# First attention with the probabilities as matmul weights, a rounded output projection of two pairs and the mask on VectorE; gated layer with its weights split by column halves

## The chip, the core and the metric

The program runs on one NeuronCore of a Trainium2 chip. Five engines work side by side, each through its own instructions in order: PE (TensorE, matmuls), ACT (ScalarE), DVE (VectorE), POOL (GpSimd) and SP (SyncE, which issues DMAs here). They wait for each other by semaphores. The metric is the device time of one execution in microseconds; less is better. Times of one kernel agree within 0.1% here (1783.04 to 1784.0 us).

## What is computed

Two transformer-like layers over 32 samples of 64 tokens with 256 features. The change touches two stages of the first layer. The first is a conditioned attention with 16 heads of 64:

```python
y = x @ weight[subject_id].T + bias[subject_id]          # _L0_cond_ref, one weight per sample
qkv = y @ wqkv; q, k = rope(q), rope(k); q = q / 8
logits = q @ k.T + causal                                # 0 or -1e10
x = x + (softmax(logits) @ v).reshape(b, s, 1024) @ wo   # _L0_attn_ref
```

The second is a gated feed-forward layer with one of 5 experts per sample and one shared set of weights (256 to 1024 to 256), whose two results are mixed later:

```python
def _gated_ffn(x, wi0, wi1, wo):
    return (gelu(x @ wi0) * (x @ wi1)) @ wo
```

## The kernel before, in words

**Rounded passes.** A value is split into a high part, rounded to a type that TensorE multiplies in one pass, and a low part, the remainder. `mm3` multiplies high by high, high by low and low by high: three one-pass matmuls in place of one exact fp32 matmul, which the trace shows as two records.

**First attention** (`attention0`). Two samples (128 tokens) are a pair; there are 16. `steps` writes out step -1 to 17 one after the other. Step i projects pair i, finishes the softmax and the context of pair i-1, does the output projection of pair i-2 and conditions pair i+1. On PE a step is: `project` of chunks 0 and 1, `out_project(i-2)`, chunks 2 and 3, `qk_transposed` 0 and 1, `probs_transposed(i-1)`, chunks 4 and 5, `condition(i+1)`, `qk_transposed` 2 and 3, `context(i-1)`, then `scores(i)`, which begin with a matmul of the identity with the mask. Chunks 0 to 3 are q and k, chunks 4 and 5 are v. `project` alternates between two banks of the matmul result memory, so chunk c+2 needs chunk c to have been read: DVE reads q and k in `rotate` (two operations a chunk), POOL adds the two (`added`), and PE transposes the sum. DVE opens a step with `softmax(i-1)` (maximum and subtraction, twice), then rotates chunks 0 and 1, sums the exponentials, takes the reciprocal, adds the output projection of pair i-2 to xT and rotates chunks 2 and 3. POOL multiplies the exponentials by the reciprocal, and `probs_transposed` waits for that. The order is the order of the code; a wait holds all that stands behind it on its engine. The first attention is written out in full; `route`, a row of small DVE operations that sorts the samples by expert, stands in step 0.

**Gated layer** (`gated_ffn`). 11 blocks of 256 tokens with the weights of an expert, then 8 with the shared ones: 19 units of 8 hidden tiles (`f`). PE does `up(f)` (12 matmuls) and `down(f-2)` (6 matmuls). Per tile ACT does the gelu and rounds, DVE multiplies (`hf`) and takes the low part (`hl`). The next unit's weights are prepared within this unit in six pieces (halves of w0, w1 and w2): ACT rounds (`hi`), POOL takes the low parts of w0 and w1 (`lo`), DVE those of w2. POOL also gathers the next tokens and takes their low part (`xgl`).

Of the kernel before, what the change touches and what calls it, by code (L numbers as in the profile page):

```python
# [7 lines left out]
F32 = mybir.dt.float32  # L8
# [7 lines left out]
P = 128  # L16
# [63 lines left out]
def build_program(nc, io, out):  # L80
    ctx = ExitStack()
    with ctx:
# [27 lines left out]
        oh_sub = sb("oh_sub", [E0, B])  # L110
# [8 lines left out]
        with ExitStack() as c:  # L119
            with ExitStack() as c2:  # L120
# [3 lines left out]
                attention0(nc, io, banks, sb, sem, xT, ident, mask, cols, samp, samp_i, oh_sub, oh_lora,  # L124
# [35 lines left out]
def attention0(nc, io, banks, sb0, sem, xT, ident, mask, cols, samp, samp_i, oh_sub, oh_lora,  # L160
               oh_lang10, slot_sample, block_expert, b_ws, b_w):

    with ExitStack() as c:
        def sb(name, shape, dt=F32):
# [6 lines left out]
        wo = sb("wo", [P, QF // P, D])  # L171
        rope = sb("rope", [P, 4, HD0])
        btab = sb("btab", [E0, D])
        biasT = sb("biasT", [P, KT, B])
        wsub = [sb(f"wsub{k}", [P, 2, KT, D]) for k in range(2)]
        yT = [sb(f"yT_{part}", [P, KT, P], F32R) for part in ("hi", "lo")]
# [6 lines left out]
        ident_r = sb("ident_r", [P, P], F32R)  # L183
        mask_r = sb("mask_r", [P, 8, S], F32R)
        sc = sb("sc", [P, 2, 8, S])
# [5 lines left out]
        ctxT = sb("ctxT", [P, QF // P, P])  # L191

        NS = BLOCKS * SLOTS
        same = ctxT[0:1, :, :].rearrange("p k n -> p (k n)").rearrange("p (a b) -> p a b", b=B)
        hit = prT[0:1, :, :].rearrange("p h n -> p (h n)")[:, 0:NS // 2 * B].rearrange("p (q b) -> p q b", b=B)

        rt = {n: sb("rt_" + n, [1, *s]) for n, s in dict(
            es=(E2, B), j8=(E2, B // SLOTS), ee=(E2, E2), ll=(B, B), q=(BLOCKS * SLOTS,),
            sm=(BLOCKS * SLOTS, B), em=(BLOCKS * SLOTS,),
            kk=(BLOCKS,)).items()}  # L200
# [21 lines left out]
        a_zero, a_tab, a_bias_ready, a_bias, a_routed, a_slots = (sem(n) for n in (  # L222
            "a_zeroed", "a_tables", "a_bias_ready", "a_bias_copied", "a_routed", "a_slots_found"))
        a_const, a_cond, a_yt = (sem(n) for n in ("a_mask_rounded", "a_cond_ready", "a_y_lo"))
# [4 lines left out]
        a_tp_ready, a_tp, a_c_ready, a_c, a_o_ready, a_o = (sem(n) for n in (  # L229
            "a_trp_ready", "a_trp_copied", "a_ctx_ready", "a_ctx_copied", "a_out_ready", "a_out_added"))  # L230
# [16 lines left out]
        with nc.Block() as block:  # L247
            @block.sync
            def _(sp):
                sp.dma_start(samp_i[:, :, :], io["idx"].partition_broadcast(P)).then_inc(a_small, 16)  # L250
                for dst, name in ((ident, "ident"), (cols, "cols"), (btab, "c0_bias"), (mask, "mask0")):
                    sp.dma_start(dst[:, :], io[name]).then_inc(a_small, 16)
# [3 lines left out]
                sp.wait_ge(a_small, 96)  # L256
# [5 lines left out]
                for p in range(PAIRS):  # L262
                    wait(sp, a_cond, p - 1)
                    for s in range(2):
                        e = sp.value_load(samp_i[0:1, 0, p * 2 + s:p * 2 + s + 1], min_val=0, max_val=E0 - 1)
                        sp.dma_start(wsub[p % 2][:, s, :, :], io["c0_wT"][bass.ds(e, 1), :, :].rearrange(
                            "e (k p) o -> p (e k) o", p=P)).then_inc(a_w[p % 2], 16)
                    if p == 0:
                        for ch in range(4):
                            load_w(ch)  # L270
                    if p == 1:
# [3 lines left out]
                        sp.dma_start(wo[:, :, :], io["a0_wo"].rearrange("(k p) n -> p k n", p=P)).then_inc(a_wo, 16)  # L275
                        for n in rt:
                            sp.dma_start(rt[n][:], io["rt_" + n]).then_inc(a_route, 16)

                sp.wait_ge(a_slots, 1)
                sp.wait_ge(a_wlo, 4)  # L280
                sp.wait_ge(a_wvlo, 2)
# [4 lines left out]
            def _(pool):  # L286
                pool.memset(kpad[:, :, :, :], 0.0).then_inc(a_zero, 1)
                for t in vb:
                    pool.memset(t[:, :, :, :, :], 0.0).then_inc(a_zero, 1)
# [29 lines left out]
            def _(pe):  # L319

                pe.wait_ge(a_tab, 2)
                for k in range(KT):
                    mm = pe.matmul(banks[7][:, k * B:(k + 1) * B], btab[:, k * P:(k + 1) * P], oh_sub[:, :],
                                   start=True, stop=True)
                mm.then_inc(a_bias_ready, 1)
# [22 lines left out]
                def qk_transposed(i, f):  # L348
                    pe.wait_ge(a_add, 4 * i + f + 1)
                    if f < 2:  # L350
                        wait(pe, a_tq, 4 * (i - 1) + f + 3)
                        if f == 0:
                            wait(pe, a_o, i - 1)
# [7 lines left out]
                def out_project(p):  # L361
                    if p == 0:
                        pe.wait_ge(a_wo, 16)
                    pe.wait_ge(a_c, 2 * p + 2)
                    wait(pe, a_o, p)
                    wait(pe, a_tq, min(4 * (p + 1) + 4, 4 * PAIRS))
                    for o in range(KT):
                        for k in range(QF // P):
                            mm = pe.matmul(banks[6][:, o * P:(o + 1) * P], wo[:, k, o * P:(o + 1) * P],
                                           ctxT[:, k, :], start=k == 0, stop=k == QF // P - 1)  # L370
                    mm.then_inc(a_o_ready, 1)

                def probs_transposed(p):
                    pe.wait_ge(a_p, p + 1)
                    for f in range(2):
                        wait(pe, a_c, 2 * (p - 1) + f + 1)
# [5 lines left out]
                def condition(p):  # L382
                    pe.wait_ge(a_x, 16 if p < XA // P else 32)
                    pe.wait_ge(a_w[p % 2], 32 * (p // 2 + 1))
                    wait(pe, a_s, 2 * (p - 2) + 1)
                    for s in range(2):
                        at = slice(p * P + S * s, p * P + S * s + S)
                        for o in range(KT):
                            for k in range(KT):
                                mm = pe.matmul(banks[4][:, o * P + S * s:o * P + S * s + S],  # L390
                                               wsub[p % 2][:, s, k, o * P:(o + 1) * P], xT[:, k, at],
                                               start=k == 0, stop=k == KT - 1)
                    mm.then_inc(a_cond, 1)

                def context(p, g):
                    pe.wait_ge(a_tp, 2 * p + g + 1)
                    pe.wait_ge(a_v, 2 * p + 2)
                    for j in range(4):
                        for s in range(2):
                            mm = pe.matmul(banks[3 * g][:, j * P + S * s:j * P + S * s + S],  # L400
                                           vb[p % 2][:, s, 4 * g + j, :, :], prT[:, 4 * g + j, half(s)],
                                           start=True, stop=True)
                    mm.then_inc(a_c_ready, 1)

                def scores(p):
                    if p == 0:
                        pe.wait_ge(a_const, 2)
                    for j in range(2):
                        if j == 0 and on(p + 1):
                            pe.wait_ge(a_yt, p + 2)  # L410
                        wait(pe, a_s, 2 * (p - 1) + j + 1)
                        pe.matmul(banks[4 + j][:, :], ident_r[:, :], mask_r[:, :, :], start=True, stop=False)
                    for j in range(2):
                        pe.wait_ge(a_tq, 4 * p + j + 3)
                        for t in range(4):
                            for s in range(2):
                                mm = pe.matmul(banks[4 + j][half(s), t * P:(t + 1) * P], qT[:, 4 * j + t, half(s)],
                                               kpad[:, 4 * j + t, :, half(s)], start=False, stop=t == 3)
                        mm.then_inc(a_s_ready, 1)

                def step(i):
                    if on(i):
                        project(i, 0)
                        project(i, 1)
                    if on(i - 2):
                        out_project(i - 2)
                    if on(i):
                        project(i, 2)
                        project(i, 3)
                        qk_transposed(i, 0)  # L430
# [1880 lines left out]
```

## Time and profile before

| what | us |
|---|---|
| median of 3 runs (lowest, highest) | 1783.09 (1783.04, 1784.0) |
| the profiled execution's own time | 1782.65 |
| its span, first to last instruction | 1780.9 |
| PE busy in the span | 1651.0 (93%) |
| DVE, ACT, POOL busy in the span | 1048.8, 679.8, 609.9 |

The profile is of one execution. Busy time of PE counts each matmul until its result is out, so back-to-back matmuls overlap. PEclk is the TensorE clock granted, as a share of 2.4 GHz (0.5 is 1.2 GHz). A timeline row merges equal instructions that follow each other.

### The profile page before, as it was taken

What the parts mean: (1) busy time and instruction counts of PE and PEld (TensorE: products, weight loads), DVE (VectorE), ACT (ScalarE), POOL (GpSimd) and SP (SyncE); (2) the same over time, 40 slices, a digit from 0 to 9 for tenths busy, and PEclk for the clock granted to TensorE, in tenths of its full rate; (3) what the DMA queues carried; (4) which work ended last, traced back from release to release, by engine and by line L of the source; (5) the groups of instructions that cost most, each with busy time, mean ns of one, the idle gap of its engine ahead of it and who ended that gap; (6) DMA issues with size and microseconds to landing.
All of it is one profiled execution on the core that took longest, in us unless ns stands there. A gap on an engine that the chain in (4) does not pass through costs nothing. (4 is left out here: it accounts for less than half of the span.)

```text
span 1780.9 us, 31095 instructions
## 1 busy us (share of the span) xinstructions
PE 1651.0 (93%) x11392; PEld 1444.8 (81%) x11392; DVE 1048.8 (59%) x1827; ACT 679.8 (38%) x1346; POOL 609.9 (34%) x448
## 2 busy tenths in 40 slices
PE   4999999996999999967999999999999899989987
PEld 3899999986888899954888888888888678878776
DVE  5444444436777754346677777777767622256735
ACT  3444444435555633322332332323322321123354
POOL 3333333316666721133443434424423300022223
PEclk8999999988999999978999999999999699999988
DMA  5000000204544500011100101100000300022001
GB/s 195 20 25 25 24 25 25 78 1 145 165 163 148 170 1 1 0 36 37 36 5 33 36 1 36 35 0 35 0 0 0 109 1 0 1 56 52 2 1 48
DMA packets 58629, 78.83 MB, mean 44 GB/s; under 512 B 13697, under 2 KB 47858, under 8 KB 58526
## 3 DMA queue, kind: packets, MB, share of 16 engines
q1 hardware_dynamic: 58526, 77.45, 13.6%
q8 instruction: 65, 1.06, 0.3%
q14 instruction: 38, 0.31, 0.1%
HBM read 75.34 MB, written 2.10 MB: 43 GB/s over the span
## 5 line engine op out<-in xcount | busy, mean ns | idle before, releaser
L1203 POOL TENSOR_TENSOR m_af<-m_gu,m_sg 128x512 f32<-128x512 f32 x128 | 165.5, 1293 | 359.7 <-DVE m_gu L1298 359.7
L654 PE MATMUL bank<-h_hi,mw0h 128*128 128x512 f32 x512 | 201.6, 394 | 0.0
L655 PE MATMUL bank<-h_lo,mw0h 128*128 128x512 f32 x512 | 200.8, 392 | 0.0
L656 PE MATMUL bank<-h_hi,mw0l 128*128 128x512 f32 x512 | 200.4, 391 | 0.0
L1217 ACT ACTIVATE ah<-m_af 128x512 fp32r<-128x512 f32 x128 | 80.9, 632 | 267.9 <-POOL m_af L1203 267.9
L296 POOL TENSOR_TENSOR qk<-rc,rs 128x512 f32<-128x512 f32 x64 | 81.2, 1280 | 249.5 <-DVE rs L594 248.4
L654 PE MATMUL bank<-mw1h,ah 128*128 128x256 f32 x512 | 148.6, 290 | 16.0 <-DVE al L1303 15.8
L1288 DVE TENSOR_SCALAR m_ga<-bank,gub 128x512 f32<-128x512 f32 x128 | 96.0, 750 | 110.4 <-PE bank L656 102.5
L656 PE MATMUL bank<-mw1h,al 128*128 128x256 f32 x512 | 145.5, 284 | 0.0
L655 PE MATMUL bank<-mw1l,ah 128*128 128x256 f32 x512 | 144.9, 283 | 0.0
L890 DVE TENSOR_TENSOR hf<-bank,ge 128x256 f32<-128x256 f32 x152 | 64.6, 425 | 128.6 <-ACT ge L828 125.2
L1303 DVE TENSOR_TENSOR al<-m_af,ah 128x512 fp32r<-128x512 f32 x128 | 112.7, 880 | 35.5 <-ACT ah L1217 35.3
L857 DVE TENSOR_TENSOR hl<-hf,hh 128x256 fp32r<-128x256 f32 x152 | 130.2, 856 | 0.1
L828 ACT ACTIVATE ge<-bank 128x256 f32<-128x256 f32 x152 | 58.4, 384 | 186.7 <-PE bank L656 186.7
L654 PEld LDWEIGHTS bank<-mw1h,ah 128*128 128x128 f32 x512 | 97.5, 190 | 29.9 <-issue 20.8
L1227 ACT ACTIVATE m_sg<-m_ga 128x512 f32<-128x512 f32 x128 | 79.9, 624 | 109.8 <-DVE m_up L1291 109.8
L656 PEld LDWEIGHTS bank<-h_hi,mw0l 128*128 128x128 f32 x512 | 96.7, 189 | 20.7
L654 PEld LDWEIGHTS bank<-h_hi,mw0h 128*128 128x128 f32 x512 | 96.7, 189 | 19.8 <-DVE m_up L1291 1.3
L655 PEld LDWEIGHTS bank<-h_lo,mw0h 128*128 128x128 f32 x512 | 96.9, 189 | 17.9
L654 PE MATMUL bank<-xgh,w0h 128*128 128x256 f32 x304 | 88.4, 291 | 20.6 <-DVE xgl L903 11.5
L655 PEld LDWEIGHTS bank<-mw1l,ah 128*128 128x128 f32 x512 | 98.1, 192 | 1.5
L654 PE MATMUL bank<-hh,w2h 128*128 128x256 f32 x304 | 90.3, 297 | 8.8 <-issue 3.2
(320 smaller groups left out, 4483.1 us busy)
## 6 DMA issues: line engine op xcount, KB each, us to landing
w0s<-in_c_Wi SPq DMA_DIRECT2D x11, 1024.0 KB, 4.9
w1s<-in_c_Wi SPq DMA_DIRECT2D x11, 1024.0 KB, 4.8
w2s<-in_c_Wo SPq DMA_DIRECT2D x11, 1024.0 KB, 5.5
wsub<-in_c_wT SPq DMA_DIRECT2D x32, 256.0 KB, 3.0
wgs<-in_m_guT SPq DMA_DIRECT2D x8, 1024.0 KB, 4.9
wds<-in_m_dnT SPq DMA_DIRECT2D x8, 512.0 KB, 3.4
f_w<-in_f_w SPq DMA_DIRECT2D x64, 64.0 KB
outT<-xT SPq DMA_DIRECT2D x8, 256.0 KB, 2.2
```

Source lines behind the costliest of these rows:

```text
L296: pool.tensor_tensor(qk[:, ch * 512:(ch + 1) * 512], rc[ch % 2][:, :], rs[ch % 2][:, :], ALU.add).then_inc(a_add, 1)
L654: pe.matmul(out, w[0], x[0], start=start, stop=False)
L655: pe.matmul(out, w[0], x[1], start=False, stop=False)
L656: return pe.matmul(out, w[1], x[0], start=False, stop=stop)
L828: act.activation(ge[f % 2][:, :], banks[f % 2][:, 0:SW], ACT.Gelu_apprx_tanh).then_inc(b_ge, 1)
L857: dve.tensor_tensor(hl[f % 2][:, :], hf[f % 2][:, :], hh[f % 2][:, :].bitcast(F32), ALU.subtract).then_inc(b_hl, 1)
L890: dve.tensor_tensor(hf[f % 2][:, :], banks[2 + f % 2][:, 0:SW], ge[f % 2][:, :], ALU.mult).then_inc(b_hf, 1)
L1203: pool.tensor_tensor(af[j % 2][:, :], gu[j % 2][:, :], sg[j % 2][:, :], ALU.mult).then_inc(m_a, 1)
L1217: act.activation(ah[par][:, j, :], af[j % 2][:, :], ACT.Copy).then_inc(m_ah, 1)
L1227: act.activation(sg[j % 2][:, :], ga[j % 2][:, :], ACT.Sigmoid, scale=SWIGLU_ALPHA).then_inc(m_sg, 1)
L1288: dve.tensor_scalar(ga[j % 2][:, :], banks[j % 2][:, :], gub[:, bass.ds(e, 1), j:j + 1].rearrange("p a b -> p (a b)"), LIMIT, ALU.add, ALU ...
L1303: dve.tensor_tensor(al[par][:, j, :], af[j % 2][:, :], ah[par][:, j, :].bitcast(F32), ALU.subtract).then_inc(m_al, 1)
```

## The change

In the first attention the bias is loaded as a row per sample, and the condition comes out with tokens on partitions, is biased by DVE into `ysb` and transposed on PE (`y_transposed`, behind `scores`), rounded by ACT and DVE. The mask is no longer multiplied on PE: DVE adds it from the scores' bank into `ex`, and the maximum and the subtraction are taken there. In `context` the probabilities are the weights and v streams, so that the context comes out with tokens on partitions; ACT copies it (`cx`), PE transposes it in the next step (`context_transposed`), ACT and DVE split it, and one `out_project` in every odd step from 3 on does two pairs in rounded passes. `route` moves from step 0 to step 3. In the gated layer w0 and w1 are cut by column halves, so that a unit's first four tiles need the first three pieces; the low part of the tokens is made behind the first piece; `down` lags by three tiles; w2's low parts are made at tiles 0 and 2 of the unit that uses them; the loops are written out.

```diff
+        ysb = sb("ysb", [P, D])
-        vb = [sb(f"v{k}", [P, 2, HEADS // 2, 2, HD0]) for k in range(2)]
+        vb = sb("vb", [P, 2, HEADS // 2, 2, HD0])
...
+                        sp.dma_start(brow[p % 2][half(s), :], io["c0_bias"][bass.ds(e, 1), :].rearrange("e d -> (e d)").partition_broadcast(S)).then_inc(
+                            a_w[p % 2], 16)
...
+                def out_project(m):
+                    if m == 0:
+                        pe.wait_ge(a_wolo, 1)
+                    pe.wait_ge(a_clo, 4 * m + 4)
+                    wait(pe, a_c, 4 * m + 4)
                     for o in range(KT):
                         for k in range(QF // P):
-                            mm = pe.matmul(banks[6][:, o * P:(o + 1) * P], wo[:, k, o * P:(o + 1) * P],
-                                           ctxT[:, k, :], start=k == 0, stop=k == QF // P - 1)
+                            mm = mm3(pe, banks[3][:, o * 2 * P:(o + 1) * 2 * P], [w[:, k, o * P:(o + 1) * P] for w in wo_2],
+                                     [t[:, k, :] for t in cT], k == 0, k == QF // P - 1)
...
+                            wait(pe, a_o, p // 2)
+                            wait(pe, a_c, 2 * (p - 1) + 2)
...
+                        for k in range(KT):
+                            mm = pe.matmul(banks[0][half(s), 0:D], xT[:, k, p * P + S * s:p * P + S * s + S],
+                                           wsub[p % 2][:, s, k, :], start=k == 0, stop=k == KT - 1)
...
-                            mm = pe.matmul(banks[3 * g][:, j * P + S * s:j * P + S * s + S],
-                                           vb[p % 2][:, s, 4 * g + j, :, :], prT[:, 4 * g + j, half(s)],
-                                           start=True, stop=True)
+                            mm = pe.matmul(banks[3 * g][half(s), j * P:(j + 1) * P], prT[:, 4 * g + j, half(s)],
+                                           vb[:, s, 4 * g + j, :, :], start=True, stop=True)
...
-                        pe.matmul(banks[4 + j][:, :], ident_r[:, :], mask_r[:, :, :], start=True, stop=False)
...
+                def softmax(p):
+                    for j in range(2):
+                        dve.wait_ge(a_s_ready, 2 * p + j + 1)
+                        wait(dve, a_tp_ready, 2 * (p - 1) + j + 1)
+                        dve.tensor_tensor(ex[:, 8 * j:8 * j + 8, :], banks[4 + j][:, :].rearrange("p (h n) -> p h n", n=S),
+                                          bcast(mask[:, :], 1, 8), ALU.add).then_inc(a_mask, 1)
...
-                    if i == 0:
+                    if i == 3:
                         route()
                     if on(i + 1):
                         p = i + 1
+                        dve.wait_ge(a_cond, p + 1)
+                        dve.tensor_tensor(ysb[:, :], banks[0][:, 0:D], brow[p % 2][:, :], ALU.add).then_inc(a_y, 1)
...
+        LAG = 3
...
+        HI_AT = (0, 1, 3, 4, 6, 7)
+        ORDER = ((0, 0), (0, 1), (1, 0), (1, 1))
...
+                        pe.wait_ge(b_wlo01, 4 * u + (3 if f == 0 and u else 4))
...
-                        if f >= PIECES and weights:
-                            lo(u + 1, f - 2, 1 - par)
+                        if f in (0, 2) and 0 < u <= BLOCKS:
+                            lo(u, 4 + f // 2, u % 2)
```

DVE in one step of the first attention, before (from `yT_lo` of pair i to the reciprocal; `mx` and `sc` are the softmax, `rc` and `rs` one rotated chunk):

```order
L637 SCALAR_TENSOR_TENSOR yT_lo<-bank,biasT,yT_hi 128x64 x3
L599 TENSOR_REDUCE mx<-bank 128x8 [waits a_s_ready]
L602 TENSOR_TENSOR sc<-bank,mx 128x512 [waits a_exp,a_max]
L599 TENSOR_REDUCE mx<-bank 128x8 [waits a_s_ready]
L602 TENSOR_TENSOR sc<-bank,mx 128x512 [waits a_exp,a_max]
L593 TENSOR_TENSOR rc<-bank,rope 128x512 [waits a_rope_added,a_qk_ready]
L594 TENSOR_TENSOR rs<-bank,rope 128x512
L593 TENSOR_TENSOR rc<-bank,rope 128x512 [waits a_rope_added,a_qk_ready]
L594 TENSOR_TENSOR rs<-bank,rope 128x512
L619 TENSOR_REDUCE sm<-ex 128x16 [waits a_probs,a_exp]
L621 RECIPROCAL ri<-sm 128x16 [waits a_sum]
```

The same stretch of DVE in the changed kernel:

```order
L655 TENSOR_TENSOR yT_lo<-bank,yT_hi 128x256 [waits a_y_hi]
L603 TENSOR_TENSOR ex<-bank,mask 128x512 [waits a_trp_ready,a_s_ready] x2
L608 TENSOR_REDUCE mx<-ex 128x8 [waits a_s_masked]
L610 TENSOR_TENSOR ex<-ex,mx 128x512 [waits a_max]
L608 TENSOR_REDUCE mx<-ex 128x8 [waits a_s_masked]
L610 TENSOR_TENSOR ex<-ex,mx 128x512 [waits a_max]
L596 TENSOR_TENSOR rc<-bank,rope 128x512 [waits a_rope_added,a_qk_ready]
L597 TENSOR_TENSOR rs<-bank,rope 128x512
L596 TENSOR_TENSOR rc<-bank,rope 128x512 [waits a_rope_added,a_qk_ready]
L597 TENSOR_TENSOR rs<-bank,rope 128x512
L627 TENSOR_TENSOR ctxT_lo<-bank,ctxT_hi 128x4x128 [waits a_ctx_hi] x2
L634 TENSOR_REDUCE sm<-ex 128x16 [waits a_probs,a_exp]
```

Four operations of 512 columns have come in ahead of the sum: two mask additions ahead of the maximum, and the two low parts of the context behind the rotation.

PE of the changed kernel at the seam of two steps, from the second transpose of y to the output projection of an odd step (L669 to L671 are `mm3`):

```order
L399 MATMUL bank<-ident,ysb 128x128
L418 MATMUL bank<-ident,cx 128x128 [waits a_ctx_lo,a_trqk_copied,a_ctx_copied]
L418 MATMUL bank<-ident,cx 128x128 x3
L418 MATMUL bank<-ident,cx 128x128 [waits a_ctx_lo]
L418 MATMUL bank<-ident,cx 128x128 x3
L669 MATMUL bank<-wqkv_hi,yT_hi 128x512 [waits a_v_copied,a_y_lo]
...
L671 MATMUL bank<-wqkv_hi,yT_lo 128x512
L669 MATMUL bank<-ctxT_hi,wo_hi 128x256 [waits a_ctx_copied,a_ctx_lo,a_wo_lo]
L670 MATMUL bank<-ctxT_lo,wo_hi 128x256
```

PE of the kernel before at the same seam:

```order
L417 MATMUL bank<-kpad,qT 64x128 x7
L654 MATMUL bank<-wqkv_hi,yT_hi 128x512 [waits a_v_copied,a_y_lo]
...
L656 MATMUL bank<-wqkv_hi,yT_lo 128x512
L369 MATMUL bank<-ctxT,wo 128x128 [waits a_trqk_copied,a_ctx_copied,a_wo_in]
L369 MATMUL bank<-ctxT,wo 128x128 x15
L654 MATMUL bank<-wqkv_hi,yT_hi 128x512 [waits a_rope_done]
```

The projection of chunk 0 now stands behind a transpose of y, and the output projection waits for `a_ctx_lo`, which DVE gives in the same step, where it waited for an ACT copy of the step before.

## Rows read from the trace of the kernel before

**Rows 1.** Windows: one step and all steps; length, busy us of engines, clock, DMA.

```profile
core 0: us, PE busy (x) PEld busy (x) DVE busy (x) ACT busy (x) POOL busy (x), PEclk, DMA share, GB/s
203.90:226.20 22.30, 22.30 (x176) 20.24 (x174) 10.30 (x20) 10.73 (x24) 6.98 (x5) 1.00 0.10 25
49.90:380.60 330.70, 329.85 (x2564) 298.24 (x2562) 153.00 (x281) 160.13 (x356) 104.69 (x75) 1.00 0.10 30
```

**Rows 2.** Timeline of PE in one step: start us, length us, engine, line, operation.

```profile
206.76 3.73 PE L369 MATMUL bank<-ctxT,wo 128*128 128x128 f32 x32
210.24 0.48 PE L654 MATMUL bank<-wqkv_hi,yT_hi 128*128 128x512 f32 x1
...
214.73 0.48 PE L654 MATMUL bank<-wqkv_hi,yT_hi 128*128 128x512 f32 x1
...
217.56 1.89 PE L390 MATMUL bank<-xT,wsub 128*128 128x64 f32 x16
219.29 1.05 PE L358 MATMUL bank<-ident,qk 128*128 128x128 f32 x8
220.17 3.68 PE L400 MATMUL bank<-prT,v 128*128 128x64 f32 x32
223.67 0.71 PE L412 MATMUL bank<-mask_r,ident_r 128*128 128x512 f32 x2
224.31 1.97 PE L417 MATMUL bank<-kpad,qT 128*64 128x128 f32 x32
226.20 0.50 PE L654 MATMUL bank<-wqkv_hi,yT_hi 128*128 128x512 f32 x1
```

**Rows 3.** Timeline of DVE and POOL behind the scores of that step.

```profile
225.45 0.69 DVE L599 TENSOR_REDUCE mx<-bank 128x8 f32<-128x512 f32 x1 [4.08 <-PE bank L417]
...
228.10 0.68 DVE L593 TENSOR_TENSOR rc<-bank,rope 128x512 f32<-128x512 f32 x1
...
230.50 1.21 DVE L619 TENSOR_REDUCE sm<-ex 128x16 f32<-128x1024 f32 x1
231.74 0.25 DVE L621 RECIPROCAL ri<-sm 128x16 f32<-128x16 f32 x1
232.07 1.91 POOL L311 TENSOR_TENSOR ex<-ex,ri 128x1024 f32<-128x1024 f32 x1
```

**Rows 4.** One line's instructions: ACT copies of 128x256 from a bank; ns min/median/max.

```profile
L1838 ACT ACTIVATE ctxT<-bank x16: 384/384/384, 1583.7 to 1704.6; 128x256 f32<-128x256 f32 x16
```

**Rows 5.** Timeline of the first pairs: `route` begins, what follows it, who waits.

```profile
31.39 0.30 DVE L556 TENSOR_TENSOR r_oh<-samp,rt_es 1x160 f32<-1x160 f32 x1
...
44.93 0.84 DVE L637 SCALAR_TENSOR_TENSOR yT_lo<-bank,biasT,yT_hi 128x64 fp32r<-128x64 f32 x4
45.92 1.19 PE L412 MATMUL bank<-mask_r,ident_r 128*128 128x512 f32 x2 [7.30 <-DVE yT_lo L637]
```

**Rows 6.** Timeline of the last pair: its scores, and the last addition.

```profile
378.72 1.97 PE L417 MATMUL bank<-kpad,qT 128*64 128x128 f32 x32
...
402.24 0.43 DVE L626 TENSOR_TENSOR xT<-bank,xT 128x256 f32<-128x256 f32 x1 [17.16 <-PE bank L369]
```

**Rows 7.** Windows: a wait of PE in a later stage, and what follows.

```profile
1384.20:1388.60 4.40, 0.00 (x0) 0.00 (x0) 4.10 (x6) 1.26 (x2) 2.38 (x2) 0.84 0.00 0
1387.20:1393.90 6.70, 5.26 (x24) 5.26 (x25) 2.02 (x4) 0.63 (x1) 0.00 (x0) 0.50 0.00 0
```

**Rows 8.** Windows: one unit of an expert, one unit with the shared weights.

```profile
454.69:474.76 20.07, 18.52 (x144) 17.53 (x145) 15.35 (x28) 11.73 (x23) 13.87 (x9) 1.00 0.50 159
669.80:687.20 17.40, 17.40 (x145) 17.32 (x145) 7.04 (x19) 6.03 (x18) 1.90 (x2) 1.00 0.01 1
```

**Rows 9.** Lines of the gated layer: low parts on DVE and POOL; ns min/median/max.

```profile
L857 DVE TENSOR_TENSOR hl<-hf,hh x152: 414/417/2090, 419.4 to 775.0; 128x256 fp32r<-128x256 f32 x152
L730 POOL TENSOR_TENSOR w0l<-w0s,w0h x23: 2349/2423/2611, 407.3 to 621.1; 128x1024 fp32r<-128x1024 f32 x23
L881 DVE TENSOR_TENSOR w2l<-w2s,w2h x24: 1210/1218/1626, 413.6 to 635.2; 128x1024 fp32r<-128x1024 f32 x24
```

More of the change, by code:

```diff
@@ L319, in _ @@
             def _(pe):
-                pe.wait_ge(a_tab, 2)
-                for k in range(KT):
-                    mm = pe.matmul(banks[7][:, k * B:(k + 1) * B], btab[:, k * P:(k + 1) * P], oh_sub[:, :],
-                                   start=True, stop=True)
-                mm.then_inc(a_bias_ready, 1)
+                pe.wait_ge(a_small, 80)
                 def project(i, ch):
@@ L383, in condition, with y_transposed @@
                     pe.wait_ge(a_x, 16 if p < XA // P else 32)
-                    pe.wait_ge(a_w[p % 2], 32 * (p // 2 + 1))
-                    wait(pe, a_s, 2 * (p - 2) + 1)
+                    pe.wait_ge(a_w[p % 2], 64 * (p // 2 + 1))
+                    wait(pe, a_c, 2 * (p - 2) + 1)
                     for s in range(2):
[L387 to L392, printed above, removed]
-                    mm.then_inc(a_cond, 1)
+                        for k in range(KT):
+                            mm = pe.matmul(banks[0][half(s), 0:D], xT[:, k, p * P + S * s:p * P + S * s + S],
+                                           wsub[p % 2][:, s, k, :], start=k == 0, stop=k == KT - 1)
+                    mm.then_inc(a_cond, 1)
+                def y_transposed(p):
+                    pe.wait_ge(a_y, p + 1)
+                    for k in range(KT):
+                        mm = pe.transpose(banks[0][:, D + k * P:D + (k + 1) * P], ysb[:, k * P:(k + 1) * P], ident[:, :])
+                    mm.then_inc(a_yt_ready, 1)
                 def context(p, g):
@@ L482, in v_copy @@
                         for h in range(2):
[L483 removed]
+                            last = act.activation(vb[half(h), s, 4 * ch:4 * ch + 4, h, :], bank[half(s), :, h, :],
                                                   ACT.Copy)
                     last.then_inc(a_v, 1)
[L487 to L493 removed]
                 def step(i):
@@ L499, in step @@
                             act.activation(wchunk([t[0] for t in w3_2], ch), wchunk(w3, ch), ACT.Copy).then_inc(a_whi, 1)
-                        act.wait_ge(a_zero, 3)
+                        act.wait_ge(a_zero, 2)
+                    if i == 1:
+                        act.wait_ge(a_wo, 16)
+                        act.activation(wo_2[0][:, :, :], wo, ACT.Copy).then_inc(a_wohi, 1)
+                    if on(i - 2):
+                        p = i - 2
+                        for g in range(2):
+                            act.wait_ge(a_tc_ready, 2 * p + g + 1)
+                            wait(act, a_o_ready, p // 2)
+                            act.activation(cT[0][:, 4 * g:4 * g + 4, (p % 2) * P:(p % 2 + 1) * P],
+                                           banks[6 + g][:, :].rearrange("p (t n) -> p t n", n=P), ACT.Copy).then_inc(a_chi, 1)
                     if on(i - 1):
@@ L510, in step @@
                     if on(i - 1):
-                        p_copy(i - 1, 0)
-                        p_copy(i - 1, 1)
+                        p = i - 1
+                        for g in range(2):
+                            act.wait_ge(a_c_ready, 2 * p + g + 1)
+                            wait(act, a_tc_ready, 2 * (p - 1) + g + 1)
+                            act.activation(cx[:, 8 * g:8 * g + 8, :], banks[3 * g][:, :].rearrange(
+                                "p (h d) -> p h d", d=HD0), ACT.Copy).then_inc(a_c, 1)
                     if on(i):
+                        k_copy(i, 2)
+                        k_copy(i, 3)
                         v_copy(i, 0)
@@ L742, in prepare @@
                     if weights:
-                        for q in range(4):
+                        lo(v, 0, par)
+                    x_lo(v, par)
+                    if weights:
+                        for q in range(1, 4):
                             lo(v, q, par)
-                    x_lo(v, par)
                 gather(0)
@@ L882, in lo, with unit @@
                                       ALU.subtract).then_inc(done, 1)
-                def unit(u, par, last=scatter, weights=True):
+                def unit(u):
                     for f in range(FT):
@@ L905, in _ @@
                 lo(0, 5, 0)
[L906 to L916 removed]
+                for u in range(UNITS):
+                    unit(u)
+                h_lo(FT * UNITS - 1)
+                for j in range(KT):
+                    store(UNITS - 1, j)
 def load_experts_weights(sp, io, e, ws, m_w, m_wlo):
```

367 lines of the change are left out of this document (161 added, 206 removed).

## The prediction, made before the changed kernel was run

> **What bounds the kernel now.** I read the windows first, then PE's timeline of one step, then what DVE and POOL do behind the scores of that step. In the first attention PE is the bound: in a step of 22.30 us it is busy all of it, and over 15 steps for 329.85 of 330.70 us, while DVE has work for 10.30 of the 22.30 us [rows 1]. What PE does less is therefore gained only as long as nothing that it waits for is late. In the gated layer a unit of an expert takes 20.07 us and one with shared weights 17.40 us, with 144 matmuls in both [rows 8]: 2.67 us of each of the 11 expert units are waits, and 17.40 / 144 = 0.121 us is the price of a one-pass matmul of 256 columns.
>
> **PE's work in a step.** From the starts in [rows 2]: the context 3.50 us (220.17 to 223.67), the mask 0.64, the scores 1.89, the output projection 3.48, the condition 1.73, eight transposes 0.88, two chunks of the projection 2.83. With the change:
> - The context takes the form of the scores (16 matmuls, 64 weight columns, 128 streaming columns, two halves of the result side by side), so I price it by that row: 1.89, a gain of 1.6. If it stayed what it is, 3.50.
> - The mask goes: 0.64 gained.
> - The output projection of two pairs is 48 one-pass matmuls of 256 columns, 48 x 0.121 = 5.8 us in every second step; before, 7.0 for two pairs.
> - The condition becomes 4 exact matmuls of 256 columns. By the scores 128 columns cost 0.118 us with halves side by side: 4 x 2 x 0.118 = 0.95 if all four overlap, 1.9 if none do. The halves follow each other only once, so I take 1.6.
> - Ten transposes are new, two of y and eight of the context: 0.22 and 0.88.
>
> PE's work in an even step is 0.22 + 0.88 + 2 x 2.83 + 0.88 (probabilities) + 2 x 0.88 + 1.89 + 2.83 + 1.6 + 1.89 = 17.6 us, in an odd step 23.4, on average 20.5 where it was 22.3. By PE alone 1.8 us a step would be gained.
>
> **What PE waits for.** The orders show that this isn't all. I lay out a step from the moment when the last score matmul of pair i-1 is issued (226.20 in [rows 2]), with 0.1 to 0.15 us from an end to a waiting engine's start (44.93 + 0.84 to 45.92 in [rows 5]).
> - y: it used to be ready ahead of the scores. Now two transposes (0.22, out at 0.4), an ACT copy of 0.38 [rows 4] and a DVE operation of 0.43 (that of 402.24 in [rows 6] has its shape) end at 1.3, so chunk 0 begins at 1.4. The transposes of the context fill 0.22 to 1.1; 0.3 is waited. Chunks 0 and 1 end at 4.25.
> - DVE opens `softmax` behind `yT_lo`, at 1.25. The mask additions are two operations of 128x512 from a bank, like the rotation's four in 2.40 us (228.10 to 230.50): 1.2. Maximum and subtraction, twice, took 2.65 (225.45 to 228.10) [rows 3]. So the rotation begins at 5.1, has read chunk 0 at 6.4 and ends at 7.5. The two low parts of the context take 1.2: done at 8.75. Sum and reciprocal take 1.57 up to POOL's start, POOL's multiplication 1.91 [rows 3]: probabilities at 12.2.
> - Even step: chunk 2 needs chunk 0's bank and begins at 6.5 (2.2 waited); chunks 2 and 3 end at 9.3. The next thing on PE is the transpose of the probabilities, at 12.25 (2.9 waited); before, the output projection and four more chunks lay there. Behind it come 0.88 + 0.88 + 1.89 + 0.88 + 2.83 + 1.6 + 1.89 = 10.85: the step takes 23.1 us.
> - Odd step: PE stands at the output projection from 4.25 to 8.9, since it needs the low part that DVE makes behind this step's softmax and rotation (4.65 waited); chunks 2 and 3 are queued behind it. It ends at 14.7, the chunks at 17.5. DVE rotates chunk 3 until 19.0 and then adds the output (0.7); the second half of the probabilities needs that bank and waits until 19.8, the first half having filled 0.44 us. Then 10.4 us more: 30.2 us.
>
> The mean is 26.65, 4.35 us more than now: PE works less and waits 6 us a step. ACT (10.73 busy of 22.30 [rows 1], plus two copies) and POOL (6.98) have room. SP's two more loads a pair are issued a whole step ahead of their use, and the expert's first weights wait only for `route` and the splits, early in the stage; both are hidden.
>
> **The sum for the first attention.** Steps 1 to 15: step 1 has no output projection, but DVE splits wo in it (two times 1.22 [rows 9]), some 24 us; then 7 x 23.1 + 7 x 30.2 = 373.1. Together 397 instead of 330.7 [rows 1]: +66. `route` lasts from 31.39 to 44.93, and PE waits 7.30 us behind it [rows 5]; that goes, and y's detour costs about 1 us at the start: -6. In step 3 `route` begins behind the addition of the output, at 19.8 on my clock, and holds y of the next pair until 33.4 where PE is ready at 30.2: +3.5. The end, from the last scores' issue (about 380.6) to the last addition, is 22 us now [rows 6]; it gets a transpose of the context, its split and a longer last projection at a low clock: +5.
>
> **The clock.** In a later stage a wait of 4.40 us, with no matmul in it, came with a fall: the clock's mean in it is 0.84, and in the 6.7 us behind its fall 0.50 [rows 7], which is 1.2 instead of 2.4 GHz. The wait of 4.65 us in the seven odd steps is longer. If the output projection runs its first 5.5 us at half clock, 2.7 us are lost. I take five of seven: +14; bounds are none, and +43 with all seven (19) and a fall of 6.7 us, half lost, in each even step too (24).
>
> **The gated layer.** The low part of the tokens no longer stands behind four weight pieces on POOL, and `down` has a tile more of slack; both waits of PE should go. What remains is DVE. Its `hl` takes 0.42 us at the median and up to 2.09, a POOL piece 2.35 to 2.61 [rows 9]; the long ones are those that lie beside POOL's pieces. A unit gives POOL four pieces of 2.5 and `xgl`, which is half as large (11.3), during which DVE gets one `hl` each; the other three tiles take DVE about 3 x 1.3 (three operations of 0.42 each, an estimate), and two parts of w2 2 x 1.22, now between the contended tiles: 17.6, and 19.0 by my estimate with what doesn't fit together. Gain 11 x 1.07 = 12; bounds are none and 11 x 2.67 = 29. The load of the next w2 now follows its split at tile 2 and lands just before ACT needs it at tile 6; a wait there is inside the bounds. Written-out loops cost nothing: the first attention is written out already and its 32 records of the output projection follow each other in 3.48 us [rows 2]. The Trainium skill, page "SBUF — State Buffer", section "Who interferes with whom", says that a VectorE operation with two SBUF inputs and a GpSimd operation that reads SBUF shut each other out for a whole instruction. The long `hl` rows agree; by that rule DVE and POOL can't do with less than about 4 x 2.35 + 1.2 + 8 x 0.42 + 2 x 1.22 = 16.4 us and the gathers, so that most of the 29 us would be out of reach.
>
> **Sum.** +66 - 6 + 3.5 + 5 + 14 - 12 = +70.5 on the profiled 1782.65 (whose span is 1780.9; the median of the runs is 0.44 higher): about 1853.
>
> **Rivals.**
> - PE stays the bound and the change gains. For it the waits would have to be hidden: PE's work gives 15 x -1.8 = -27, the gated layer -12, the start, `route` and the end +2.5: 1746. For it speaks that PE has no wait in these steps now; against it, that the low part of the context stands behind `softmax` and two rotations on DVE, in the same step. It decides below a mean wait of some 2 us a step; I have 6. Chance 0.06.
> - No fall of the clock: 1839. The waits are cut into pieces by work. Chance 0.25.
> - A fall in every step: 1882. Chance 0.2. The Trainium skill, page "TensorE: Matmul & The Clock Gate", section "HAM oscillation — how this bites in real kernels", describes it: matmul bursts that are parted by a recurring wait start cold each time. Only the 4.40 us row here agrees.
> - The gated layer gains all of its waits: 1836. `LAG` gives DVE a tile of slack; the contended `hl` speak against it. Chance 0.12.
> - My case: 0.37.
>
> **How the numbers follow.** The likeliest is 1853. The range 1812 to 1888 takes in no fall with a full gain in the gated layer (1822), waits that are each a sixth shorter (-10), and falls in every step. This kernel's runs differ by 0.05%, so 0.2% (3.6 us) can be told from no change. Faster 0.06 is the first rival; 0.02 for the narrow band; slower 0.92.
>
> **What would show it.** Right: PE waits for `ctxT_lo` ahead of the output projection, 4 to 5 us in each odd step, for `rs` ahead of chunk 2 and for POOL's `ex` ahead of the transposes in even ones; steps of 23 and 30 us in turn; context at 1.9; clock 0.5 behind the long waits; expert units of 18 to 20 us. Wrong: steps near 20.5 without such waits, or a softmax on DVE that takes much less than 3.9 us.

## The result, and the profile after

The changed kernel takes 1850.74 us (median of 4 runs, 1850.18 to 1852.76) where the kernel before took 1783.55 beside it: a ratio of 1.038, 95% interval 1.0367 to 1.0393. The profiled execution took 1852.76 us, its span is 1851.0. The windows of its trace, in the order: steps 1 to 15 of the first attention, an odd step, an even step, a stretch in each of the two behind a wait, a unit of an expert, a unit with the shared weights.

```profile
core 0: us, PE busy (x) PEld busy (x) DVE busy (x) ACT busy (x) POOL busy (x), PEclk, DMA share, GB/s
38.90:454.60 415.70, 331.54 (x2453) 278.96 (x2451) 199.49 (x336) 173.73 (x343) 105.63 (x75) 0.91 0.10 29
205.72:236.48 30.76, 24.76 (x193) 21.34 (x191) 12.75 (x21) 11.47 (x23) 6.93 (x5) 0.94 0.08 23
236.48:260.61 24.13, 19.29 (x144) 15.67 (x143) 11.92 (x20) 11.68 (x23) 6.91 (x5) 0.93 0.10 28
214.83:218.25 3.42, 3.42 (x18) 3.42 (x17) 1.01 (x2) 0.00 (x0) 1.90 (x1) 0.50 0.02 5
248.97:252.38 3.41, 3.41 (x20) 3.08 (x20) 0.00 (x0) 2.04 (x4) 2.09 (x2) 0.50 0.00 0
588.66:608.04 19.38, 18.05 (x146) 17.44 (x145) 16.98 (x27) 12.05 (x24) 14.08 (x9) 1.00 0.46 161
774.10:791.38 17.28, 17.28 (x147) 17.28 (x146) 6.92 (x19) 6.03 (x18) 1.90 (x2) 1.00 0.01 2
```

Beside [rows 1] the reader is to see two things: PE is busy for as long as before (331.54 against 329.85 us), and the fifteen steps are 85.0 us longer. Nearly all that was added is PE standing still, 84.2 us; before it was 0.9. The fourth and the fifth row are a second loss, which the busy time hides: PE works there at a granted clock of 0.50 (1.2 instead of 2.4 GHz), and its busy time stays the same only because the work itself became less. The last two rows answer to [rows 8].

The stages of the two spans: the end of the first scores moves from 49.9 to 38.9 us, -11.0; steps 1 to 15, +85.0; from there to the last addition (480.28 + 0.69 = 480.97) 26.4 us where it was 22.1, +4.3; the first 18 of the 19 units of the gated layer 333.9 us (492.0 to 825.9) where they took 343.1, -9.2. Together +69.1, and the spans differ by 70.1.

PE's timeline of the odd step, with what ended each wait in brackets:

```profile
205.72 0.44 PE L399 MATMUL bank<-ident,ysb 128*128 128x128 f32 x2
206.00 1.04 PE L418 MATMUL bank<-ident,cx 128*128 128x128 f32 x8
207.09 0.50 PE L669 MATMUL bank<-wqkv_hi,yT_hi 128*128 128x512 f32 x1
...
209.72 0.39 PE L671 MATMUL bank<-wqkv_hi,yT_lo 128*128 128x512 f32 x1
214.51 0.38 PE L669 MATMUL bank<-ctxT_hi,wo_hi 128*128 128x256 f32 x1 [4.40 <-DVE ctxT_lo L627]
...
221.68 0.39 PE L669 MATMUL bank<-wqkv_hi,yT_hi 128*128 128x512 f32 x1
...
224.41 0.60 PE L383 MATMUL bank<-ident,ex 128*128 128x128 f32 x4
226.55 0.66 PE L383 MATMUL bank<-ident,ex 128*128 128x128 f32 x4 [1.54 <-DVE xT L646]
...
228.01 1.97 PE L407 MATMUL bank<-vb,prT 128*64 128x128 f32 x32
229.91 1.09 PE L359 MATMUL bank<-ident,qk 128*128 128x128 f32 x8
...
233.71 1.09 PE L392 MATMUL bank<-wsub,xT 128*64 128x256 f32 x8
234.62 1.92 PE L427 MATMUL bank<-kpad,qT 128*64 128x128 f32 x32
```

PE's two waits in the even step behind it:

```profile
242.88 0.50 PE L669 MATMUL bank<-wqkv_hi,yT_hi 128*128 128x512 f32 x1 [2.02 <-DVE rs L597]
...
248.66 1.72 PE L383 MATMUL bank<-ident,ex 128*128 128x128 f32 x8 [2.77 <-POOL ex L318]
```

ACT's copy of the context's high parts in the odd step:

```profile
206.63 1.09 ACT L509 ACTIVATE ctxT_hi<-bank 128x512 fp32r<-128x512 f32 x2
```

What DVE does from the start of that step:

```profile
206.62 0.42 DVE L655 TENSOR_TENSOR yT_lo<-bank,yT_hi 128x256 fp32r<-128x256 f32 x1 [2.09 <-ACT yT_hi L535]
206.96 1.28 DVE L603 TENSOR_TENSOR ex<-bank,mask 128x512 f32<-128x512 f32 x2
...
210.79 0.68 DVE L596 TENSOR_TENSOR rc<-bank,rope 128x512 f32<-128x512 f32 x1
...
213.18 1.28 DVE L627 TENSOR_TENSOR ctxT_lo<-bank,ctxT_hi 128x512 fp32r<-128x512 f32 x2
214.38 1.21 DVE L634 TENSOR_REDUCE sm<-ex 128x16 f32<-128x1024 f32 x1
...
223.25 0.69 DVE L596 TENSOR_TENSOR rc<-bank,rope 128x512 f32<-128x512 f32 x1 [7.38 <-PE bank L671]
```

DVE has no gap from 206.62 to 215.9. The low parts of the context, whose input is there at 207.7 (206.63 + 1.09), stand behind six operations of the softmax and four of the two rotations; PE waits 4.40 us for them. Then DVE waits 7.38 us itself, for chunks that are queued behind PE's wait and the output projection. Each engine waits for the other in turn: this is how 24.8 us of PE's work and 12.8 of DVE's become a step of 30.8 us. Waits of PE over all steps (in total, times, longest):

```profile
PE bank L669 <- DVE ctxT_lo L627: 26.4, 6, 4.4
PE bank L383 <- POOL ex L318: 21.3, 8, 3.5
PE bank L669 <- DVE rs L597: 14.4, 8, 2.0
PE bank L383 <- DVE xT L646: 10.8, 7, 1.5
```

Three single waits make most of the rest: 5.1 us for `ysb` behind `route`, 0.9 for `yT_lo` in step 1, and 4.5 in step 3, for which the trace has no releaser; it stands ahead of the first output projection, where the other six stand for `ctxT_lo`.

### The profile page after: what moved, and what is told of

Same layout as the page of the kernel before. It is cut to its first block and busy times, and to the rows that moved or that the text cites. A ratio compares the mean times of both kernels' runs of the same rounds, so it can differ in the third digit from the quotient of the medians.

```text
span 1851.0 us, 30358 instructions
## 1 busy us (share of the span) xinstructions
PE 1639.4 (89%) x11260; PEld 1415.4 (76%) x11260; DVE 1099.3 (59%) x1855; ACT 697.6 (38%) x1329; POOL 610.1 (33%) x446
## 5 line engine op out<-in xcount | busy, mean ns | idle before, releaser
L669 PE MATMUL bank<-h_hi,mw0h 128*128 128x512 f32 x512 | 201.9, 394 | 0.0
L671 PE MATMUL bank<-h_hi,mw0l 128*128 128x512 f32 x512 | 200.7, 392 | 0.0
L669 PE MATMUL bank<-mw1h,ah 128*128 128x256 f32 x512 | 148.7, 290 | 15.9 <-DVE al L1299 15.7
L671 PE MATMUL bank<-mw1h,al 128*128 128x256 f32 x512 | 145.5, 284 | 0.0
L858 DVE TENSOR_TENSOR hl<-hf,hh 128x256 fp32r<-128x256 f32 x152 | 125.7, 827 | 0.2 <-ACT hh L827 0.2
L669 PEld LDWEIGHTS bank<-mw1h,ah 128*128 128x128 f32 x512 | 97.5, 190 | 29.9 <-issue 20.7
L671 PEld LDWEIGHTS bank<-h_hi,mw0l 128*128 128x128 f32 x512 | 96.9, 189 | 20.8
L669 PEld LDWEIGHTS bank<-h_hi,mw0h 128*128 128x128 f32 x512 | 97.0, 189 | 19.8 <-DVE m_up L1287 1.3
L669 PE MATMUL bank<-xgh,w0h 128*128 128x256 f32 x304 | 88.0, 290 | 19.2 <-DVE xgl L905 11.8
L669 PE MATMUL bank<-wqkv_hi,yT_hi 128*128 128x512 f32 x192 | 81.5, 425 | 19.0 <-DVE rs L597 14.4
```

The source lines that it names most:

```text
L669: pe.matmul(out, w[0], x[0], start=start, stop=False)
L671: return pe.matmul(out, w[1], x[0], start=False, stop=stop)
L858: dve.tensor_tensor(hl[m % LAG][:, :], hf[m % 2][:, :], hh[m % LAG][:, :].bitcast(F32), ALU.subtract).then_inc(b_hl, 1)
```

## The experiments

Two kernels split the change, three move or fill what PE waits for, two take the gated layer apart, one puts the mask back, two build on what these showed. The changed kernel is the base unless the text says otherwise; ratios are to the kernel before.

**The first attention of before with the gated layer of the change, and the reverse.**

> First attention as before, gated layer as in the change. My theory, from the traces of both kernels (units 1 to 18 of the gated layer took 343.1 us before and 333.9 us after): the gated layer's change stands by itself and gives 9 to 10 us, so about 1774 against 1783.6. Rival: its gain comes from what the new attention leaves behind (its tables, its last unit's weights loaded earlier); then no change, 1783.6, or less than a third of it.

1776.79 us, 0.9962 (0.9948 to 0.9976). Expert units take 19.43 us here too, and the first 18 units 332.4 us where they took 343.1. The stage gave the 9 to 10 us that were expected, but the median only 6.3 of these 10.8; the later stages, whose code is the same, took 9.4 us more in the profiled execution, which at 1781.08 was the longest of the five runs. What of this is chance stays open.

> First attention of the change, gated layer as before. My theory: the two parts add up; the gated layer alone gave 6.3 us in the median of its runs and 11 us in its own stage, so 1857 to 1862 (the change 1850.7). Rival (the gated layer's gain depends on the other part): 1851.

1857.94 us, 1.0419 (1.0402 to 1.0436): 7.2 us above the change. The parts add up within the spread of the runs, and the loss is the attention's.

**The context's low parts earlier on DVE**; in odd steps `between()` makes those of pair i-2, and they are left out behind the rotations:

```diff
                                           bcast(mask[:, :], 1, 8), ALU.add).then_inc(a_mask, 1)
+                    between()
                     for j in range(2):
                         at = ex[:, 8 * j:8 * j + 8, :]
```

> The change, but in odd steps DVE makes the two low parts of the context between the mask additions and the maxima instead of behind both rotations. My theory (PE's wait of 4.4 us ahead of the output projection is a matter of DVE's order): the low parts are there at 3.7 us of the step, PE goes on at 4.3, chunk 2 finds its bank free at about 9.9, the probabilities come at 12.2 to 13 and the odd steps last 25 to 26 us where they lasted 30.8: seven times 5 is 35, so 1812 to 1820, and no wait for ctxT_lo of over 1 us. Rival A (the pure work of PE or the form of the new matmuls is the bound): no gain of over 5 us, 1846 to 1851. Rival B (the wait only moves on, to the rotation or the probabilities, which now come 1.3 us later): odd steps of 28 to 30 us, 1832 to 1846.

1802.70 us (1798.36 to 1806.35), 1.0112 (1.0087 to 1.0136), 48 us less: more than expected. In PE's timeline of an odd step the projection now follows the last chunk:

```profile
194.54 0.39 PE L674 MATMUL bank<-wqkv_hi,yT_lo 128*128 128x512 f32 x1
194.77 0.28 PE L672 MATMUL bank<-ctxT_hi,wo_hi 128*128 128x256 f32 x1
```

Windows of an odd and an even step of this kernel:

```profile
190.55:215.18 24.63, 23.03 (x193) 20.00 (x191) 12.76 (x21) 11.47 (x23) 7.00 (x5) 1.00 0.10 28
215.18:239.14 23.96, 19.11 (x145) 15.64 (x143) 11.92 (x20) 11.66 (x23) 6.90 (x5) 0.93 0.10 28
```

The odd step is 6.1 us shorter with the same instructions: 4.4 of the wait and 1.7 of the clock, which no longer falls there. That two operations of 0.6 us in another place on DVE give back this much shows that the wait was DVE's order; rival A falls, and so does B. What came on top of the expected 35 us is the clock in the odd steps, 7.4 us in step 3, and three even steps that take 22.5 us where they took 24.1; the next run shows why such a step can be shorter.

**The output projection behind chunks 2 and 3 on PE:**

```diff
-                    if on(i - 2) and i % 2:
-                        out_project((i - 3) // 2)
                     if on(i):
                         project(i, 2)
                         project(i, 3)
+                    if on(i - 2) and i % 2:
+                        out_project((i - 3) // 2)
```

> The change, but on PE the output projection stands behind chunks 2 and 3 instead of ahead of them; DVE's order is untouched. My theory: chunk 2 begins when its bank is free, at 6.5 us of the step, the chunks end at 9.4, when the low part (8.75) is there, the projection ends at 15 to 16.5 and the odd step lasts 26 to 27.5 us where it lasted 30.8: seven times 3.3 to 4.8, so 1817 to 1828; the wait for ctxT_lo is gone and one of 2.2 us ahead of chunk 2 is there in every step. Rival A (PE's work or the form of the matmuls): 1846 to 1851. Rival C (the output's addition on DVE, behind the rotation, sets the second half of the probabilities): it is later by no more than the projection's end, so it would show as a wait for xT of 1.5 us or more and steps of 28 us or more, 1831.

1806.64 us, 1.0131 (1.0114 to 1.0148). Odd steps take 25.8 us (one 27.3, and step 3 with `route` 30.2), chunk 2 waits 2.02 us, the wait for `ctxT_lo` is gone from the steps. The same wait yields to a move on either engine. Two odd steps and two even ones:

```profile
192.41:219.75 27.34, 24.91 (x193) 21.18 (x191) 12.61 (x21) 11.47 (x23) 6.93 (x5) 0.94 0.08 25
242.26:268.05 25.79, 23.36 (x192) 19.97 (x191) 12.62 (x21) 11.47 (x23) 6.95 (x5) 1.00 0.08 26
268.05:290.59 22.54, 19.28 (x145) 15.28 (x143) 11.91 (x20) 11.36 (x23) 6.89 (x5) 0.92 0.11 31
364.69:388.85 24.16, 19.31 (x144) 15.66 (x143) 11.91 (x20) 11.62 (x23) 6.90 (x5) 0.93 0.00 1
```

It gave more than I expected, since the clock stays at 1.00 in odd steps of 25.8, and since four even steps take 22.5 us. In these four the clock falls too, but ahead of the wait for POOL's `ex`: PE comes later to that wait, which is 1.2 to 1.5 us instead of 2.77. In the even step of 24.16 us the fall lies behind that wait. Even steps without any fall take 22.55 us with the fillers of the next run: so a fall ahead of a wait that other engines set cost nothing here, and one behind it 1.6 us.

**Fillers in the waits:** matmuls whose results nobody reads; n is 32 ahead of the output projection and 20 ahead of the probabilities in even steps.

```diff
+                def fill(n):
+                    for _ in range(n):
+                        pe.matmul(banks[3][:, 0:2 * P], w3_2[0][0][:, 0, 0:P], w3_2[0][0][:, 0, 0:2 * P], start=True, stop=True)
```

> The change, with matmuls whose results nobody reads put into two waits of PE: 32 one-pass matmuls of 256 columns ahead of the wait for ctxT_lo in odd steps and 20 ahead of the probabilities in even steps from 4 on; the rest is the same. My theory (the spells of 3.4 us at a clock of 0.5 that stand behind these two waits come from PE standing still): they vanish there, about 1.5 us a step in 13 steps, so 1829 to 1835, and the waits that come from DVE stay, as busy PE. Rival (the clock falls for another reason, or the fillers' own end is late): no gain, 1850, or a loss of some us. If the whole loss of the change were the clock, it would come to 1790.

1828.01 us, 1.0252 (1.0235 to 1.027). Steps 1 to 14 in this kernel:

```profile
39.76:404.05 364.29, 323.79 (x2602) 277.12 (x2600) 186.55 (x315) 161.07 (x321) 99.09 (x70) 0.99 0.11 33
```

In the change the same fourteen steps take 386.0 us at a clock of 0.91. So PE's idle time is what lowers the clock, and the falls cost at least 21.7 us in these steps, as three of them remain in this kernel; the other waits remain too. Odd steps are 29.1 to 29.4 us, even ones mostly 22.6.

**The mask back on PE**, as two matmuls ahead of the scores, the maximum taken from the bank:

```diff
+                        pe.matmul(banks[4 + j][:, :], ident_r[:, :], mask_r[:, :, :], start=True, stop=False)
```

> The change, but the mask is added by two matmuls on PE as before; DVE takes the maximum from the bank and writes the difference to ex. My theory (DVE's order is what PE waits for): DVE's work ahead of the rotations falls by 1.2 us a step, PE's rises by 0.64, all within waits in odd and in even steps; each step is 0.6 to 1.2 us shorter, 15 steps 9 to 18: 1833 to 1842. Rival (PE's work counts): 15 times 0.64 longer, 1860.

1841.19 us, 1.0324 (1.0307 to 1.0341). The longest wait for `ctxT_lo` is 3.2 us, that for `rs` 0.8, each 1.2 less; with the longer scores the fourteen steps are 10.0 us shorter, 0.7 a step. Not all of that is the mask: in steps with the same fall of the clock it gives 0.4 us (odd 30.36 for 30.75, even 23.78 for 24.13), less than the 0.6 that was the least expected, and two even steps in which the clock doesn't fall (22.2 us) and shorter first steps give the rest. The time lies in the expected range partly by luck. The mask on DVE, 0.64 us cheaper for PE by itself, costs about 0.4 us a step here.

**POOL's weight pieces cut to 8 columns** from the third unit's on (most of the low parts of w0 and w1 is left out):

```diff
+                    part = [piece(t, q)[:, 0:1, 0:8] if v > 1 else piece(t, q) for t in (wl[par], ws, wh[par])]
```

> The change, but from the third unit's weights on POOL makes only 8 columns of each of the four low parts of w0 and w1 (the rest of these parts is left out, so the time is that of a kernel that does less). My theory (expert units are long because DVE's hl and w2l stand beside POOL's pieces): hl falls to 0.42 us and w2l from up to 3.4 to 1.22, the waits of PE for hf and hl go, and units 1 to 10 last 17.3 to 17.8 us instead of 19.4: 16 to 20 us gained, 1831 to 1835. Rival (DVE's own amount of work, the w2 parts and the scatter, is the cause): units stay above 18.8 us, under 7 us gained.

1831.71 us, 1.0265 (1.0248 to 1.0282), 19.0 less. All units but the first take 17.28 us, as with shared weights, and PE has no wait in them. The low part of w2 on DVE in the change (min, median, max in ns), 24 of them:

```profile
L883 DVE TENSOR_TENSOR w2l<-w2s,w2h x24: 1210/1220/3439, 491.9 to 712.2; 128x1024 fp32r<-128x1024 f32 x24
```

and without POOL's pieces:

```profile
L883 DVE TENSOR_TENSOR w2l<-w2s,w2h x24: 1210/1218/1305, 491.3 to 690.5; 128x1024 fp32r<-128x1024 f32 x24
```

The same operation takes 1.22 us alone and up to 3.44 beside a piece. DVE's own amount of work isn't the cause: it is in this kernel too. The Trainium skill, page "SBUF — State Buffer", section "Who interferes with whom", has a VectorE operation with two SBUF inputs contend with a GpSimd operation that reads SBUF; this run agrees (1.22 us against 3.44).

**A lag of two tiles** (`LAG = 2`):

> The change, but with LAG at 2, so that down follows up by two tiles as it did before; POOL's new order and the halves of the weights stay. My theory: the third tile of slack covers hl operations of 2 us beside POOL's pieces, which a lag of two tiles would show as waits of PE for hl of 0.5 to 1.5 us an expert unit: 5 to 17 us slower, 1856 to 1868, with units of 20 us or more. Rival (the gain of the gated layer comes from the earlier xgl alone): units stay at 19.4 us, 1851.

1881.04 us, 1.0551 (1.0533 to 1.0569), 30.3 slower, nearly twice what I expected at most. Expert units take 21.5 to 23.8 us. Waits of PE in the gated layer:

```profile
PE bank L669 <- DVE hl L858: 34.7, 22, 2.7
```

This is longer than the kernel before with the same lag (20.07). The low parts of w2 now lie at tiles 0 and 2, beside POOL's pieces; that this made the difference is argued from the 3.44 above, no run moved them back.

**Everything in another order.** The arithmetic of the change. On PE:

```diff
                         project(i, 1)
+                    if on(i + 1):
+                        condition(i + 1)
...
+                    if on(i + 1):
+                        y_transposed(i + 1)
+                    if on(i):
                         project(i, 4)
                         project(i, 5)
-                    if on(i + 1):
-                        condition(i + 1)
-                    if on(i):
                         scores(i)
-                    if on(i + 1):
-                        y_transposed(i + 1)
```

with two buffers for yT, the transposes of the context behind the condition in even steps, and on DVE the low parts inside the softmax in odd steps and behind the reciprocal in even ones, the bias of y there too, the output's addition ahead of the second rotations, and three operations of `route` a step.

> The change with the same arithmetic in another order in the first attention: y of the next pair is formed behind chunk 1 and turned ahead of chunk 4 (yT has two buffers), so that its chain lies beside chunks 4, 5 and the scores; the context's low parts are made in the softmax in odd steps and behind the reciprocal in even ones; the output is added ahead of the second two rotations; route is cut into three operations a step in steps 3 to 14. My theory (PE's waits in the change are a matter of where DVE's and PE's work stands, not of the amount): from the last score matmul, even steps 10.0 until the probabilities and 9.5 behind them, 19.5 us; odd steps 13.2 and 9.5, 22.7 us; mean 21.1 where the change had 27.5 and the kernel before 22.3. With start, tail and gated layer as in the change 1745 to 1765, below both kernels. Rival (the new operations on DVE, ACT and POOL are too many for any order): a mean of over 23 us a step, 1785 or more.

1749.39 us, 0.9804 (0.9787 to 0.9821). Windows of steps 1 to 14, an even and an odd step:

```profile
33.55:325.97 292.42, 278.40 (x2269) 231.34 (x2269) 196.33 (x315) 157.77 (x320) 97.76 (x70) 0.99 0.13 41
223.53:242.50 18.97, 17.49 (x144) 14.08 (x143) 14.26 (x23) 11.26 (x24) 6.97 (x5) 1.00 0.14 36
242.50:265.25 22.75, 22.75 (x192) 19.62 (x191) 14.45 (x24) 11.26 (x24) 7.00 (x5) 1.00 0.10 30
```

The mean is 20.9 us, below the 22.05 of the kernel before, with PE idle for 14 us in fourteen steps where the change had 78. The change's arithmetic is cheaper for PE, as had been priced; its order lost that and more. The early low parts alone gave 48 of the 101 us between the two orders; what each of the other moves gave wasn't measured.

**One weight piece from POOL to DVE**, on top of that order: POOL leaves piece 1 out, and DVE makes it with a semaphore of its own:

```diff
+                        if f == 4 and u < BLOCKS:
+                            lo(u + 1, 1, (u + 1) % 2, b_wlo0)
```

> The reordered first attention (1749.4), and in the gated layer the low part of the second half of w0 is made by DVE at tile 4 instead of by POOL, with a semaphore of its own. My theory (POOL's pieces hold up DVE; four of them cost 2.1 us a unit, as leaving them out showed): one piece fewer gives 0.5 us, and DVE's own 1.22 us fits into its idle time: 0.3 to 1 us in each of 10 units, 1739 to 1747. Rival (DVE's work counts): 0 to 1.2 us longer a unit, 1749 to 1761.

1739.02 us, 0.9753 (0.9737 to 0.9769), 10.4 less than the reordered kernel and the fastest of this study. Its runs (1737.08 to 1743.87) don't overlap with those of the reordered kernel (1745.65 to 1751.01). Expert units take 18.53 us. Giving DVE 1.22 us more work, and taking a piece of 2.6 us from POOL, shortened the unit by 0.85. The low part of w2 is no longer held up, and PE no longer waits for `hl`:

```profile
L926 DVE TENSOR_TENSOR w2l<-w2s,w2h x24: 1210/1214/1307, 388.8 to 600.2; 128x1024 fp32r<-128x1024 f32 x24
```

## Why the prediction was right

The forecast was 1853 with a loss that comes from waits; 1850.7 was measured, and the mechanism is the one that was written down. That the total is so close is partly luck: the condition was priced about 10 us too high and the clock about 8 too low, the start came out 5 us better and the gated layer 3 worse than forecast. By its steps:

- **The walk through the odd step.** Low part forecast at 8.9 us of the step, measured 8.79 (214.51 - 205.72); wait 4.65, measured 4.40; second half of the probabilities 19.8, measured 20.8, behind the slow clock. The early low parts and the later projection show the cause, on both engines.
- **The even step.** Waits of 2.2 and 2.9 forecast, 2.02 and 2.77 measured; probabilities at 12.2, measured 12.2 (248.66 - 236.48).
- **PE's prices.** Context 1.89, measured 1.90 (229.91 - 228.01). The condition was priced at 1.6 and took 0.91 (234.62 - 233.71), the lower bound given: 0.7 us a step too much, about 10 us.
- **The clock.** Five falls in odd steps, 14 us, were forecast. It falls in each of the fifteen steps, from step 6 on for 3.4 us each and for 6.8 us in steps 1, 3, 4 and 5: at least 21.7 us by the fillers. The rival with falls in every step had this right and their cost too high (43); the term was mis-sized by about 8 us, and the condition's error hid it.
- **`route`.** Step 3 takes 37.1 us, 6.3 more than the other odd steps; 5.05 of it is PE's wait for `ysb` behind `route`, where 3.5 was forecast, and the rest comes with a longer fall of the clock.
- **Start and end.** -11.0 for a forecast of -6. Beside the wait for `route` (7.30 us) the mask is gone, the scores run at full clock where they stood behind that wait, and the projections begin at 17.26 us instead of 18.38; these three weren't in the term. The end gave +4.3 for +5.
- **Gated layer.** -9.2 for -12; units of 19.38 where 19.0 was forecast. That DVE behind POOL's pieces is what remains, is shown by the kernel without them. The prediction's second working, by which DVE and POOL need 16.4 us and the gathers one after the other, didn't support that most of the 29 us were out of reach: 16.4 lies below the 17.4 of a unit without waits. One piece on DVE brought the unit to 18.53 us, 1.5 of the 2.67 us.

The rival in which PE stays the bound gave 1746. The reordered kernel reaches 1749, so the change's work does fit; that the sums are so close is partly luck, since its fifteen steps gain 19 us where the rival had 27, and its start 9 where 6 was counted. What spoke against the rival, the place of the low part on DVE, gave 48 us when it was moved; the other moves gave the rest.

## What to carry to other kernels

When an edit takes work from the bounding engine, walk one step through the in-order queues of the others: what the bound now needs in the middle of the step may stand behind work that used to be in nobody's way. Such a wait can cost twice, once as itself (4.40 us here) and once in the clock behind it (1.7 us in the odd step). An addition that is cheaper by the amount of work can be moved by a few places, on either engine, before it is given up: here the same operations took 1850.7 and 1749.4 us (with one more buffer).

## What the runs showed of the hardware

- In the change a wait of 4.40 us in odd steps, and a pair of 2.02 and 2.77 us in even ones, are followed by 3.4 us at half clock, in some early steps by 6.8. A single wait of 1.54 us (odd steps with the early low parts) is followed by none, the clock there is 1.00.
- The length of a wait alone doesn't tell whether the clock falls. With the later projection the same odd step, with a wait of 2.02 us and one of 0.35, runs at 1.00 in 25.79 us and at 0.94 in 27.34. With the mask on PE, waits of 0.82 and 2.77 us are followed by a fall in most even steps (23.78 us) and by none in two (22.2 us). What decides it, no run here shows.
- The condition's eight records of 256 columns take 0.91 us, the scores' 32 of 128 columns 1.86: the same price for a column, although the condition's halves of the result follow each other only once.
- A unit with shared weights went from 17.40 to 17.28 us with no wait in either; its loops are written out in the change. That these 0.12 us are the loops wasn't tested.
